# All shared steps ahead of the routed tiles, and the finish of each row inside its routed tile

## The edit

The last stage is gone. All 16 shared steps run ahead of the routed tiles and store their output. `h` and the shared output now lie beside each other in one DRAM tensor `hy` of 512 columns, so that one indirect gather of a row brings both. A routed tile gathers these rows, adds the shared output to its own result straight from PSUM, takes mean and variance, normalises, adds `h` and scatters finished rows to the output. The output tensor has extra rows, where the padding rows of the tiles go. VectorE does the additions and the normalise of a tile, GpSimd the rsqrt of its variance, two gathers and one scatter; ScalarE no longer copies the tile's result. The conversion of the routing table into row numbers stands behind shared step 7 instead of ahead of it.

```diff
@@ gpsimd
-            def y_scatter(t):
-                hold(pool, s_["r_y"], t + 1)
+            def hy_gather(t):
                 nc.gpsimd.indirect_dma_start(
-                    out=yr_d, out_offset=bass.IndirectOffsetOnAxis(ap=to_i[:, t:t + 1], axis=0),
-                    in_=y_r[t % 2], in_offset=None).then_inc(p_["rst"][t % 2], 16)
+                    out=hy_t[t % NXB], out_offset=None, in_=hy_d,
+                    in_offset=bass.IndirectOffsetOnAxis(ap=from_i[:, t:t + 1], axis=0)).then_inc(hy_ld[t % NXB], 16)
+
+            def r_rsqrt(t):
+                _, mv, ve, r = lns["xn"[t % 2]]
+                pool.wait_ge(s_["r_mv"], t + 1)
+                nc.gpsimd.tensor_tensor(ve[:, 0:1], mv[:, 0, 1:2], eps_o[:, 0:1], ALU.add).then_inc(s_["r_rs"], 1)
+                pool.wait_ge(s_["r_rs"], 2 * t + 1)
+                nc.gpsimd.tensor_tensor(r[:, 0:1], ve[:, 0:1], half[:, 0:1], ALU.pow).then_inc(s_["r_rs"], 1)
+
+            def out_scatter(t):
+                hold(pool, s_["r_o"], t + 1)
+                nc.gpsimd.indirect_dma_start(
+                    out=out, out_offset=bass.IndirectOffsetOnAxis(ap=to_i[:, t:t + 1], axis=0),
+                    in_=o_r[t % 2], in_offset=None).then_inc(p_["rst"][t % 2], 16)
 
             for t in range(NXB):
                 x_gather(t)
-            for t in range(NRT):
+            for par in range(2):
+                pool.wait_ge(p_["h_s"][par], 16 * (NS // 2))
+                hold(pool, p_["yst"][par], 16 * (NS // 2))
+            for t in range(NXB):
+                hy_gather(t)
+            for t in range(NRT + 3):
                 if t + NXB < NRT:
                     x_gather(t + NXB)
-                if t >= 2:
-                    y_scatter(t - 2)
...
+                if t >= 3:
+                    r_rsqrt(t - 3)
+                    out_scatter(t - 3)
+                    if t + 1 < NRT:
+                        hy_gather(t + 1)
@@ vector
-            with dve.Fori(1, NA // 2 - 1) as i:
+            with dve.Fori(1, NA // 2) as i:
                 for par in range(2):
                     sh_mid(2 * i + par, par)
-            sh_mid(NA - 2, 0)
             row_numbers()
-            sh_mid(NA - 1, 1)
-
-            sh_act(NA, 0)
-            sh_act_lo(NA, 0, 3)
+            with dve.Fori(NA // 2, NS // 2 - 1) as i:
+                for par in range(2):
+                    sh_mid(2 * i + par, par)
+            sh_mid(NS - 2, 0)
+            sh_mid(NS - 1, 1, False)
...
+            def r_sum(t, i, n):
+
+                bs, mv, _, _ = lns["xn"[n % 2]]
+                dve.wait_ge(s_["r_dn"], t + 1)
+                dve.wait_ge(hy_ld[n], 16 * (i + 1))
+                if late(t, 2):
+                    dve.wait_ge(s_["r_o"], t - 1)
+                nc.vector.tensor_tensor(f_r[n % 2], bank[5][:, 0:D], hy_t[n][:, D:2 * D], ALU.add).then_inc(s_["r_f"], 1)
+                dve.wait_ge(s_["r_f"], t + 1)
+                nc.vector.bn_stats(bs[:, 0, :], f_r[n % 2]).then_inc(s_["r_bs"], 1)
+                hold(dve, s_["r_bs"], t + 1)
+                nc.vector.bn_aggr(mv[:, 0, :], bs[:, 0, :]).then_inc(s_["r_mv"], 1)
+
+            def r_out(t, i, j, n):
+
+                _, mv, _, r = lns["xn"[n % 2]]
+                dve.wait_ge(s_["r_rs"], 2 * t + 2)
+                nc.vector.tensor_scalar(f_r[n % 2], f_r[n % 2], mv[:, 0, 0:1], r[:, 0:1],
+                                        ALU.subtract, ALU.mult).then_inc(s_["r_n"], 1)
+                dve.wait_ge(s_["r_n"], t + 1)
+                if late(j, 1):
+                    dve.wait_ge(p_["rst"][n % 2], 16 * j)
+                nc.vector.tensor_tensor(o_r[n % 2], f_r[n % 2], hy_t[n][:, 0:D], ALU.add).then_inc(s_["r_o"], 1)
+
+            def r_mid(t, i, j, n):
+
+                r_sum(t - 1, i, n)
+                r_att(t, 1 - n % 2)
+                r_out(t - 1, i, j, n)
+                r_act(t + 1, n % 2)
+
...
@@ tensor
-            with pe.Fori(1, NA // 2 - 1) as i:
+            with pe.Fori(1, NS // 2 - 1) as i:
                 for par in range(2):
                     sh_gate(2 * i + par + 1, i + par, 1 - par)
                     sh_out(2 * i + par, par)
...
@@ r_dn: the down matmuls of a routed tile
                 if late(t, 1):
-                    pe.wait_ge(s_["r_y"], t)
+                    pe.wait_ge(s_["r_f"], t)
```

More of the change, by code:

```diff
@@ L78, in build @@
 def build(nc, x, ln1s, ln1b, wq, wk, wv, wo, ln2s, ln2b, w1, b1, w2, b2, gw, shg, shu, shd, rtg, rtu, rtd, cst,
-          h_d, xn_d, xt_d, tab_d, ysh_d, yr_d, out):
+          hy_d, xn_d, xt_d, tab_d, out):
     with ExitStack() as ctx:
@@ L211, in build @@
         names = (
-            "c_load w_load xr_ld expanded zeroed sh_w ex_w tnum_ld ysh_ld "
+            "c_load w_load xr_ld expanded zeroed sh_w ex_w tnum_ld "
             "small_c pool_c x2b_done htl_done rs_x rs_n rs_a rs_y rs_h "
@@ L227, in build @@
             "sx_hi sx_lo sh_g sh_silu sh_f sh_hi sh_lo sh_down sh_y "
-            "r_t r_xt r_gu r_silu r_act r_at r_att r_dn r_y "
+            "r_t r_xt r_gu r_silu r_act r_at r_att r_dn r_f r_bs r_mv r_rs r_n r_o "
         ).split()
         s_ = {n: sem(n) for n in names}
-        par_names = "xin_ld h_s xm_s xt_s sld yst rst gat fld fst fsum fout fadd frs".split()
+        par_names = "xin_ld h_s xm_s xt_s sld yst rst".split()
         p_ = {n: [sem(f"{n}{i}") for i in range(2)] for n in par_names}
         xs_ld = [sem(f"xs_ld{i}") for i in range(NXB)]
+        hy_ld = [sem(f"hy_ld{i}") for i in range(NXB)]
         xv = x.rearrange("b (s u p) d -> (b s) p u d", u=2, p=P)
-        outv = out.rearrange("b (s u p) d -> (b s) p u d", u=2, p=P)
-        hv = h_d.rearrange("(s u p) d -> s p u d", u=2, p=P)
+        hv = hy_d[:, 0:D].rearrange("(s u p) d -> s p u d", u=2, p=P)
         xnv = xn_d.rearrange("(s u p) d -> s p u d", u=2, p=P)
-        yshv = ysh_d.rearrange("(s u p) d -> s p u d", u=2, p=P)
-        yrv = yr_d[0:TOK, :].rearrange("(s u p) d -> s p u d", u=2, p=P)
+        yshv = hy_d[:, D:2 * D].rearrange("(s u p) d -> s p u d", u=2, p=P)
         C_LOADS, W_LOADS = 6, 8
@@ L256, in build @@
         sg = [z[:, 0, :], z[:, 1, :], kk[:, 0, :], kk[:, 1, :]]
-        xs_t = [at(f"xs_t{i}", [P, D], 120 * KB + i * KB)[:, :] for i in range(NXB)]
+        xs_t = [x2b_all[:, i // 2, i % 2, :] for i in range(NXB)]
+        hy_t = [hh_all[:, i, :, :].rearrange("p u d -> p (u d)") for i in range(2)]
+        hy_t += [sx_all[:, i, :, :, :].rearrange("p g h n -> p (g h n)") for i in range(2)]
+        f_r, o_r = [xm[i][:, 0, :] for i in range(2)], [xm[i][:, 1, :] for i in range(2)]
         xst = [qt[:, :, 0:P], qt[:, :, P:2 * P]]
@@ L261, in build @@
         att_r = [st[2], st[3]]
-        f3 = (x3, x2)
-        y_r = [ot[0][:, 0:2, :].rearrange("p a n -> p (a n)"), ot[1][:, 0:2, :].rearrange("p a n -> p (a n)")]
         block = ctx.enter_context(nc.Block())
@@ L381, in _, with sh_step @@
             expert_load(0)
-            def sh_step(s, i, par, expert):
-                hold(sp, s_["sx_lo"], s + 2)
-                sh_load(s + 3, 1 - par)
+            def sh_step(s, par, expert, ahead=True):
+                if ahead:
+                    hold(sp, s_["sx_lo"], s + 2)
+                    sh_load(s + 3, 1 - par)
                 if expert:
@@ L391, in _ @@
                 for par in range(2):
-                    sh_step(2 * i + par, i, par, True)
+                    sh_step(2 * i + par, par, True)
             sp.wait_ge(s_["w_lo"], 6)
             for s in range(4, NA):
-                sh_step(s, s // 2, s % 2, s < E - 1)
+                sh_step(s, s % 2, s < E - 1)
+            with sp.Fori(NA // 2, NS // 2 - 2) as i:
+                for par in range(2):
+                    sh_step(2 * i + par, par, False)
+            for s in range(NS - 4, NS):
+                sh_step(s, s % 2, False, s + 3 < NS)
@@ L398, in _ @@
             sp.wait_ge(p_["rst"][0], 16 * ((NRT + 1) // 2))
             sp.wait_ge(p_["rst"][1], 16 * (NRT // 2))
[L402 to L452, removed]
         @block.gpsimd
@@ L543, in _ @@
             for t in range(NXB):
                 x_gather(t)
-            for t in range(NRT):
+            for par in range(2):
[4 more added lines that the diff above has]
+            for t in range(NRT + 3):
                 if t + NXB < NRT:
                     x_gather(t + NXB)
-                if t >= 2:
-                    y_scatter(t - 2)
-            for t in (NRT - 2, NRT - 1):
-                y_scatter(t)
@@ L712, in _ @@
             sh_down(1, 0, 1)
-            with act.Fori(1, NA // 2 - 1) as i:
+            with act.Fori(1, NS // 2 - 1) as i:
                 for par in range(2):
@@ L717, in _ @@
                     sh_down(2 * i + par, i, par)
[L718 to L722, removed]
+            sh_up(NS - 1, 1)
+            sh_down(NS - 2, NS // 2 - 1, 0)
+            sh_down(NS - 1, NS // 2 - 1, 1)
             def r_xt(t, par):
@@ L736, in r_silu @@
```

(105 more changed lines are left out.)

## The computation

```python
def _L0_ffn_ref(hidden_states, gate_w, sh_gate, sh_up, sh_down, rt_gate, rt_up, rt_down):
    x = hidden_states.reshape(-1, h)
    logits = x @ gate_w
    top_val = jnp.max(logits, axis=-1, keepdims=True)
    top_id = jnp.argmax(logits, axis=-1)
    score = jax.nn.sigmoid(top_val)
    xs = x * score
    g = jnp.einsum('th,ehi->eti', xs, rt_gate)
    u = jnp.einsum('th,ehi->eti', xs, rt_up)
    act = jax.nn.silu(g) * u
    y = jnp.einsum('eti,eih->eth', act, rt_down)
    onehot = jax.nn.one_hot(top_id, E, dtype=x.dtype)
    routed = jnp.einsum('eth,te->th', y, onehot)
    shared = _swiglu(x, sh_gate, sh_up, sh_down)
    return (shared + routed).reshape(b, s, h)

# x is h below: the attention block's output, added to its input
x = x + _layernorm(_L0_ffn_ref(_layernorm(x, axis=-1), ...), axis=-1)
```

## The kernel as it stood

| what | value |
|---|---|
| time, median of 3 runs | 1078.47 us (1077.69 to 1082.36) |
| profiled execution, its own time | 1073.0 us |
| its span | 1071.2 us |
| TensorE busy | 955.0 us, 89% of the span |
| VectorE, ScalarE, GpSimd busy | 615.2, 326.5, 332.4 us |
| mean granted TensorE clock | 0.974 of full speed |
| first routed gate matmul starts (chain of waits) | 745.25 us |
| last routed down matmul ends (chain of waits) | 979.44 us |
| GpSimd's small addition ahead of the power, 128x2, last stage | 210 ns, the mean of 6 |
| two neighbouring routed tiles' gate matmuls start (timeline) | 851.75 and 857.64 us |

### Its profile

The page is one execution under the profiler, slowest core; times in us unless marked ns, Lnnn a source line. Parts: engine busy times, 40 slices in busy tenths (PEclk is TensorE's granted clock), DMA queues, the critical chain, the costliest instruction groups (busy, mean ns, idle before and its releaser), DMA issues. The chain is left out here.

```text
span 1071.2 us, 19709 instructions
## 1 busy us (share of the span) xinstructions
PE 955.0 (89%) x6654; PEld 777.6 (73%) x6655; DVE 615.2 (57%) x1361; ACT 326.5 (30%) x665; POOL 332.4 (31%) x412
## 2 busy tenths in 40 slices
PE   2789998999999999999999976998999999998992
PEld 2578777778877877887787765997566666666991
DVE  5567776776767677676767646524222222223995
ACT  2234134234323423432342233434222222222330
POOL 4031331332223133222313230652233333311454
PEclk9999999999999999999999987999999999999996
DMA  5121231131212212121211214796111111112664
GB/s 158 31 40 30 80 70 30 41 70 30 59 49 52 46 40 68 29 61 47 62 27 43 57 42 166 143 223 206 36 49 39 49 43 46 44 29 91 199 198 133
DMA packets 77649, 79.14 MB, mean 74 GB/s; under 512 B 10017, under 2 KB 66018, under 8 KB 77602
## 3 DMA queue, kind: packets, MB, share of 16 engines
q1 hardware_dynamic: 72738, 68.22, 24.7%
q0 software_dynamic: 4864, 10.30, 3.4%
HBM read 46.05 MB, written 24.06 MB: 65 GB/s over the span
## 5 line engine op out<-in xcount | busy, mean ns | idle before, releaser
L1564 PE MATMUL bank<-ew,qt 128*128 x312 | 140.5, 593 | 0.9 <-ACT qt L729 0.6
L891 DVE TENSOR_TENSOR st<-bank,cs 128x512 f32<-128x512 f32 x128 | 88.2, 690 | 70.8 <-PE bank L1277 70.0
L1564 PEld LDWEIGHTS bank<-ew,qt 128*128 128x128 f32 x312 | 56.2, 190 | 57.3 <-issue 57.3
L539 POOL DMA_INDIRECT scratch_yr<-ot,vx x39 | 38.7, 994 | 151.5 <-ACT ot L742 151.5
L1275 PE MATMUL bank<-sx_hi,sgu_hi 128*128 128x256 f32 x256 | 75.1, 293 | 11.7 <-DVE sx_lo L1050 6.6
L489 POOL TENSOR_TENSOR ht_lo<-ht_x,ht_hi 128x512 fp32r<-128x512 f32 x64 | 81.3, 1303 | 0.0
L1275 PE MATMUL bank<-y2t_hi,w_hi 128*128 128x256 f32 x256 | 76.3, 298 | 3.5 <-DVE y2t_lo L932 3.3
L1275 PE MATMUL bank<-w_hi,ht_hi 128*128 128x256 f32 x256 | 78.3, 306 | 0.0
L1581 PEld LDWEIGHTS bank<-ew,st 128*128 128x128 f32 x312 | 59.2, 190 | 25.3 <-issue 19.3
L1581 PE MATMUL bank<-ew,st 128*128 x312 | 73.8, 379 | 0.9 <-DVE st L1189 0.9
L1276 PE MATMUL bank<-y2t_hi,w_lo 128*128 128x256 f32 x256 | 74.5, 291 | 0.0
(11 more groups left out here) (205 smaller groups left out, 2548.6 us busy)
## 6 DMA issues: line engine op xcount, KB each, us to landing
qx<-q_hl SPq DMA_DIRECT2D x128, 64.0 KB, 2.4
xin<-in_L_attn_inputs SPq DMA_DIRECT2D x16, 256.0 KB, 2.7
xr<-in_L_attn_inputs SPq DMA_DIRECT2D x16, 256.0 KB, 3.2
scratch_h<-hh SPq DMA_DIRECT2D x16, 256.0 KB, 2.2
scratch_xn<-xm SPq DMA_DIRECT2D x16, 256.0 KB, 2.7
scratch_xt<-x3t SPq DMA_DIRECT2D x16, 256.0 KB, 3.3
x3t<-scratch_xt SPq DMA_DIRECT2D x16, 256.0 KB, 4.6
ew<-in_L_ffn_rt_gate SPq DMA_DIRECT2D x8, 512.0 KB, 8.2
```

Source lines behind the costliest of these rows:

```text
L539: nc.gpsimd.indirect_dma_start(out=yr_d, out_offset=bass.IndirectOffsetOnAxis(ap=to_i[:, t:t + 1], axis=0), in_=y_r[t % 2], in_offset=None ...
L891: nc.vector.tensor_tensor(st[j % 4][:, :, :], (S0, S1)[j % 2][:, :].rearrange("p (h n) -> p h n", h=G), causal.rearrange("p (a n) -> p a n ...
L1564: ins = mm(bank[2 * par + a][:, :], xst[par][:, c, :], w[:, c, :], start=(c == 0), stop=(c == KC - 1))
```

## Forecast, written ahead of the run

The prediction took GpSimd's serial loop, 6.5 us against TensorE's 5.9, to pace the routed tiles. It summed -91.8 + 61 - 6 + 23 + 10 + 2 = -2 us and, allowing for small hops, said 1080 us, between 1057 and 1103 eight times in ten.

## On the chip

New time over old: 0.9844, so faster.

| | before | changed |
|---|---|---|
| time, median of 4 runs | 1078.08 us | 1061.68 us |
| range | 1076.95 to 1082.36 | 1059.14 to 1065.84 |
| ratio | | 0.9844, 95% interval 0.9803 to 0.9886 |
| profiled execution, its own time | 1073.0 us | 1065.84 us |
| its span | 1071.2 us | 1064.0 us |

The changed kernel is 16.4 us faster, 1.6%. The two profiled executions differ by 7.2 us only: the one of before is faster than all its timed runs, the one of the changed kernel is one of its four runs and the slowest of them.

What follows compares the result with a forecast made beforehand.

Steps and rivals of the forecast that it cites:

- The last stage goes, 91.8 us, and 10 us follow the last tile: End of the kernel: removing the last stage saves 91.8 us; statistics to landing after the last tile sum add 10 us.
- The last stage is not paced by TensorE, and its 528 matmuls come back in 61 us: Last stage: TensorE does not set its pace; its 528 matmuls return ahead of the routed tiles at 8.6 per us, 61 us.
- The wait for the routing table is covered, 6 us go: Stretch 720 to 730 us: one shared step later, the wait for the routing table is mostly covered, saving 6 us.
- GpSimd's serial loop takes over the pace: 6.5 us a tile, 23 us, and 2 us to fill it: Routed tiles: GpSimd's loop takes 6.5 us against TensorE's 5.9, costing 23 us over 38 tiles, plus 2 us filling at the start.
- Some 3 us added for small hops left out: Whole sum: small hops left out likelier add than save, so the sum of -2 us was put at 1080 us, no change.

## Afterwards

### Why the time fell by 16 us, and where the forecast of no change went wrong

**The main cause.** The changed kernel takes 1061.7 us instead of 1078.1 above all because the finish of the rows (sum, statistics, rsqrt, normalise, addition of `h`, store) moved from the last stage, where VectorE was busy nearly all the time, into the routed tiles, where VectorE and GpSimd had idle time. Three windows of the kernel before, one of routed tiles and two from the end of the last stage, show it; in the window from 1000 to 1020 us VectorE had been busy for 19.02 of 20 us. The line below them is from the same trace: the last group of the shared matmuls, whose last one starts at 1055.6 us.

```profile
840.00:880.00 40.00, 40.00 (x147) 24.19 (x146) 9.35 (x13) 9.14 (x20) 13.67 (x14) 1.00 0.14 46
...
1040.00:1060.00 20.00, 9.66 (x58) 9.02 (x56) 16.89 (x40) 2.43 (x7) 11.73 (x14) 0.82 0.54 172
1060.00:1072.00 12.00, 0.00 (x0) 0.00 (x0) 1.86 (x7) 0.00 (x0) 2.16 (x3) 0.50 0.20 66
```

```profile
L1277 PE MATMUL bank<-sd_lo,act_hi x64: 278/283/415, 987.2 to 1055.6; 128*128 128x256 f32 x64
```

(Columns: window, its length, busy time and count of TensorE's matmuls, TensorE's weight loads, VectorE, ScalarE and GpSimd, granted clock, DMA share, GB/s.)

The last stage had 528 matmuls, which take 63.4 us at the 0.12 us between two starts. The other 28.4 of its 91.8 us are what the finish and the waits in the stage added: 1.7 us ahead of the first matmul, 11.3 between them and 15.4 after the last. Inside the routed tiles the finish costs 9.0 us, 243.2 us instead of 234.2, and 7.4 us after the last tile, 16.4 in all. So 91.8 us became 63.4 + 9.0 + 7.4 = 79.8 us, 12 us less. In the profiled execution a larger stall ahead of the routed part took some 5 of them back, which leaves the 7.2 us between the two traces.

Two runs bear this out. With the finish as a stage by itself behind the routed tiles, and all else moved ahead as in the changed kernel, the finish took 77.8 us and the kernel 1120.9 us, 40 us more than the kernel before. With the finish inside the tiles and only the conversion of the routing table back in its old place, the kernel took 1067.5 us, 11.5 us less than the kernel before beside it (1079.0). The changed kernel is faster than that by 6 to 9 us more, by medians of different sessions, and differs from it only in the later place of the conversion.

The Trainium skill, "Perfetto Trace Analysis", section "Optimization Strategy", says of kernels with several regimes that "performance may be improved by interleaving those regimes in addition to optimizing within each regime". The runs agree and add which regimes to pair: both arrangements interleave the finish. Beside the shared matmuls it cost 28.4 us on top of them, beside the routed tiles 16.4 us.

**The last stage goes, 91.8 us, and 10 us follow the last tile.** Right in kind; the tail was 7.4 us. Its operations on VectorE and GpSimd, start and length:

```profile
1056.64 0.44 DVE xm L1130
...
1057.10 0.44 DVE bs_x L1132
...
1058.17 0.58 POOL rs_x L498
...
1058.77 0.42 DVE xm L1140
...
1059.22 0.43 DVE xm L1145
```

**The last stage is not paced by TensorE, and its 528 matmuls come back in 61 us.** Right in kind, 2 us too small, and the row given for it does not show it. The forecast set 169 matmuls in 20 us against 86 in 10 us and divided by 8.6 per us. Short windows count the matmuls at both edges; the starts lie 0.12 us apart in either window, so that TensorE ran at its full pace there too, and 528 matmuls take 63.4 us. That TensorE does not pace the stage shows later: a gap of 6.7 us at 1043.9 us, and no matmul in the last 15.4 us.

**The wait for the routing table is covered, 6 us go.** Right in size by the medians: with that wait put back one step earlier the kernel took 1067.5 us, 6 to 9 more than the changed one. But this was in part luck, as the row was misread and the changed kernel did not lose its stall. In the trace of the kernel before the 50 matmuls from 720 to 730 us are mostly the work of another wait, for the late input of a shared step (17 us from its load's start), and of the lower granted clock in that window (0.83). The table cost TensorE 0.9 us after the window. ScalarE waits for the input, TensorE for what VectorE makes of it, VectorE for the table, and TensorE again:

```profile
722.25 0.63 ACT L584 ACTIVATE sx_hi<-x3t 128x512 fp32r<-128x512 f32 x1 [6.83 <-DMA x3t<-scratch_xt]
...
724.09 0.35 PE L1275 MATMUL bank<-sx_hi,sgu_hi 128*128 128x256 f32 x1 [2.56 <-DVE act_x L1064]
...
733.08 0.18 DVE L1167 TENSOR_SCALAR xr<-vx 128x39 f32<-128x39 f32 x1 [6.33 <-DMA vx<-scratch_tab]
...
735.33 0.36 PE L1275 MATMUL bank<-sx_hi,sgu_hi 128*128 128x256 f32 x1 [0.89 <-DVE act_x L1064]
```

In the changed kernel the input came later still, 22 us after its load began, behind 1.5 MB of expert weights per step: about 11 us of missing matmuls in the profiled execution, 7 in another one. With the expert loads at half the rate no window was short of matmuls, and the kernel took 1053.7 us beside 1058.6.

**GpSimd's serial loop takes over the pace: 6.5 us a tile, 23 us, and 2 us to fill it.** This step failed, in size. The loop did take over: with nothing but one gather moved into GpSimd's wait for VectorE the routed part fell from 243 to 234.4 us, that of before, and the kernel from 1058.6 to 1047.8 us. But the loop took 6.2 and 6.3 us in turn, 6.25 in the mean, against 5.93 before, and it set the pace for 27 of the 38 distances between tiles, so that the part took 9.0 us more, not 25. In a loop of 6.20 us the hop to the scatter, the scatter and the two gathers made 4.41 us, against 4.3 forecast. The operations between them made 1.79, against 2.2: the prediction charged the power with up to 0.94 us, the time for two columns, and on one column it took 0.57; it took 0.47 for each of VectorE's two operations, which took 0.41 and 0.43. The loss is the small difference of two nearly equal numbers, so 0.25 us too much in 6.5 nearly doubled it for a tile; the forecast also charged it to 38 tiles, and 2 us for filling, where the first six distances show nothing. These 16 us too much are most of the 18 us by which the forecast of 1080 us missed, and turned a gain of 1.6% into "no change".

```profile
L484 POOL DMA_INDIRECT x2b<-scratch_xn,vx x35 | 33.2, 949 | 11.6 <-issue 10.3 <-PE bank L1451 1.2
L489 POOL DMA_INDIRECT hh<-scratch_hy,vx x20 | 19.2, 961 | 75.4 <-DMA scratch_hy<-xin 69.6 <-issue 5.5 <-PE bank L1451 0.3
...
L498 POOL TENSOR_TENSOR rs_x<-ve_x,half 128x1 f32<-128x1 f32 x18 | 10.3, 574 | 1.4
```

(Groups by line of the changed kernel from 810 to 1040 us: busy, mean ns, idle before. The last line is the 574 ns of the power on one column; in the last stage of the kernel before it took 942 ns on two.)

**Some 3 us added for small hops left out.** The loop came out shorter than forecast, hops included, so there were none to add; the sum as worked out, between 1076 and 1077 us, was nearer than the 1080 given.

**What is not located.** The traces account for 7.2 us of the 16.4 between the profiled executions, and for more where the stall was smaller. Four kernels' traces have this order of shared steps, expert loads and conversion: the changed kernel twice, the one with the moved gather and the one with the finish as a stage by itself. Their routed parts start at 813.4, 811.7, 805.2 and 803.7 us. Why the stall differs so between executions was not shown. Where the executions of the kernel before differ was not shown either; its two traces, of 1073.0 and 1074.6 us, are both of executions shorter than all its timed ones.

### What to carry to other kernels

Work of VectorE and GpSimd belongs beside the matmuls that leave these engines idle, not beside those that already need them; ask of each pair what either half takes alone. Where an in-order engine has a chain of the form "make ready, wait for another engine, send", add up the loop and compare it with the pace of the tile, and put an independent operation into the wait: here two moved lines took 8.5 us off the routed part. When the loss is the difference of two nearly equal sums, take each term from a row of the very shape that will run. And take a rate from the distance of two starts, not from the count in a short window.

### What the runs showed of the hardware

A gather of 128 rows keeps GpSimd for the same time at twice the bytes: 949 ns for rows of 1 KB, 961 ns for rows of 2 KB. The Trainium skill, "Perfetto Trace Analysis", section "DMA Instruction — SWDGE (GPSIMD)", says that the profiled end of such an instruction is the end of its descriptor generation and not of the data movement; these two rows agree, as the time does not grow with the bytes.

GpSimd's power over 128 partitions took 574 ns on one column (the mean of 35) and, as means of 5 or 6, 740 to 990 ns on two.

In the separate finish stage VectorE's normalise beside GpSimd's addition took 870 ns and the same operation without it 400:

```profile
L781 DVE TENSOR_SCALAR x<-x,mv_n,rs_n 128x256 f32<-128x256 f32 x10 | 8.3, 870 | 2.9 <-POOL rs_n L475 2.9
...
L781 DVE TENSOR_SCALAR x<-x,mv_x,rs_x 128x256 f32<-128x256 f32 x10 | 3.6, 400 | 0.0
```

In the routed tiles, where GpSimd does only gathers, scatters and one-column operations, it took 413.
